# Local attention with its heads in pairs, one head to each half of TensorE's rows or columns

## The edit

In the two score passes each head's matmul is done on its own 64 rows, the two heads of a pair one behind the other in the two halves of TensorE's rows, and the keys are no longer padded with zeros. One mask matmul of 320 columns replaces two. For the weighing the values are the stationary operand (64 columns, the two heads of a pair in the two halves of the columns) and the exponents the moving one. A second set of matmuls with stationary ones makes the sum of the weights, replicated over the 64 rows of the head. The output has features on the partitions, so the transposes back and the copy fall away. VectorE makes the reciprocal of the 256 sums on all partitions and multiplies, once for every pair, and the next but one pair's weighing waits for that. The exponent is one instruction for a pair (2 x 320 columns) and not for a head. The strings of turns are new, to fit the new stages.

```diff
 TURNS = {
...
     "gpsimd": (1,
-        "0010011010010011101001011100100001100111111010000001111110011000010011000111111010000001111110001110"
...
+        "0010011010010011101001011101000010011111101000000111111010100010010001111110100000011111101001101001"
...
@@ -950,11 +950,7 @@
 
 
         LOOK = 192
-        VL = 8 * 65 + 32
-
-        def loc_out(s, qt, h):
-
-            return bank(s, 2 + qt, WIDE, h * 65) if h < 7 else bank(s, 1, WIDE, 320 + qt * WIDE)
+        VL = 8 * 64
 
         HID = ins["L0f_w10"].shape[1] // 2
         HCH = [(c * P, min(P, HID - c * P)) for c in range(-(-HID // P))]
@@ -963,7 +959,7 @@
 
 
 
-            return carve(s, 1024, 2048, TT * VL, 640, 640, 128, 16, 16, 1024, 258)
+            return carve(s, 1024, 1024, TT * VL, 640, 640, 128, 16, 16, 1024, 258)
 
         def shift_scalar(act, step):
 
@@ -1012,66 +1008,77 @@
                         pe.wait_ge(*sig("v_copied", s).next(pe))
                     if pair >= 2:
                         pe.wait_ge(*sig("max_taken", s).next(pe))
+                    at = pair * SEQ
+                    both = [(bank(s, first + hh), slice(64 * hh, 64 * hh + 64)) for hh in range(2)]
+                    for o, q0, k0, n in ((0, 0, 0, P), (P, P, 64, LOOK)):
+                        for d, r in both:
+                            pe.matmul(d[:, o:o + n], qT[r, at + q0:at + q0 + P], kT[r, at + k0:at + k0 + n], start=o == 0, stop=False)
+                    for d, r in both:
+                        last = pe.matmul(d[:, 0:P + LOOK], w["identb"][:], w["band_qk"][:], start=False, stop=True)
+                    last.then_inc(*sig("s_ready", s).up())
+
+            def scores(s, pair):
+
+                qT, kT = loc_buf(s)[0:2]
+                at = pair * SEQ
+                for o, q0, n, kt in ((0, 0, LOOK, 0), (LOOK, P, P, 1)):
                     for hh in range(2):
-                        q, k, at, ka = qT, kT, pair * SEQ, (2 * pair + hh) * SEQ
-                        pe.matmul(bank(s, first + hh, P), q[:, at:at + P], k[:, ka:ka + P], start=True, stop=False)
-                        pe.matmul(bank(s, first + hh, P), w["identb"][:], w["band_qk"][:, 0:P], start=False, stop=True)
-                        pe.matmul(bank(s, first + hh, LOOK, P), q[:, at + P:at + SEQ], k[:, ka + 64:ka + SEQ],
-                                  start=True, stop=False)
-                        last = pe.matmul(bank(s, first + hh, LOOK, P), w["identb"][:], w["band_qk"][:, P:P + LOOK],
-                                         start=False, stop=True)
-                    last.then_inc(*sig("s_ready", s).up())
-            def scores(s, h, part):
-
-
-
-                qT, kT = loc_buf(s)[0:2]
+                        r = slice(64 * hh, 64 * hh + 64)
+                        pe.matmul(bank(s, hh, n, o), kT[r, at + kt * P:at + (kt + 1) * P], qT[r, at + q0:at + q0 + n],
+                                  start=kt == 0, stop=False)
+                for hh in range(2):
+                    pe.matmul(bank(s, hh, LOOK + P), w["identb"][:], w["band_kq"][:], start=False, stop=False)
+
+            def shift_scores(s, pair):
+
                 rows_ = loc_buf(s)[5].bitcast(BF16)
-                at = h // 2 * SEQ
-                for o, q0, n, kt, m in ((0, 0, LOOK, 0, 0), (LOOK, P, P, 1, LOOK)):
-                    d = bank(s, h % 2, n, o)
-                    if part == kt:
-                        pe.matmul(d, kT[:, h * SEQ + kt * P:h * SEQ + (kt + 1) * P], qT[:, at + q0:at + q0 + n],
-                                  start=True, stop=False)
-                        pe.matmul(d, w["identb"][:], w["band_kq"][:, m:m + n], start=False, stop=False)
-                    if part == 1:
-                        last = pe.matmul(d, w["sel3"][:, h, :], rows_[:, q0:q0 + n], start=False, stop=True)
-                if part == 1:
-                    last.then_inc(*sig("st_ready", s).up())
+                for o, q0, n in ((0, 0, LOOK), (LOOK, P, P)):
+                    for hh in range(2):
+                        last = pe.matmul(bank(s, hh, n, o), w["sel3"][:, 2 * pair + hh, :], rows_[:, q0:q0 + n],
+                                         start=False, stop=o == LOOK)
+                last.then_inc(*sig("st_ready", s).up())
 
             for s in (yield start + 31):
                 pe.wait_ge(*sig("max_taken", s).next(pe, 2))
-                scores(s, 0, 0)
-                scores(s, 1, 0)
+                scores(s, 0)
             for s in (yield start + 34):
                 pe.wait_ge(*sig("max_split", s).next(pe))
                 for t in range(TT):
                     last = pe.matmul(bank(s, 3, P, t * P), spare[s][:, t, :], w["identb"][:], start=True, stop=True)
                 last.then_inc(*sig("maxrow_ready", s).up())
 
-            def weigh(s, h):
+            def weigh(s, pair):
+
+                pr = loc_probs(s, pair)
+                v = loc_buf(s)[2]
+                o = bank(s, 2 + pair % 2).rearrange("p (two q) -> p two q", two=2)
+                for part in range(2):
+                    for kt, q0, z, at in ((0, 0, LOOK, 0), (1, P, SEQ, LOOK)):
+                        for hh in range(2):
+                            va = kt * VL + (2 * pair + hh) * 64
+                            last = pe.matmul(o[64 * hh:64 * hh + 64, part, q0:z], v[:, va:va + 64] if part == 0 else ones_sq[:, 0:64],
+                                             pr[:, hh, at:at + z - q0], start=part == 0 and kt == 0, stop=part == 1 and kt == 1, skip_group_check=True)
+                last.then_inc(*sig("o_ready", s).up())
+
+            for s in (yield start + 36):
+                pe.wait_ge(*sig("k_copied", s).next(pe))
+                shift_scores(s, 0)
+            for pair in range(1, 4):
+                for s in (yield start + 36 + 3 * pair):
+                    pe.wait_ge(*sig("exp_done", s).next(pe))
+                    scores(s, pair)
+                    shift_scores(s, pair)
+                    if pair == 3:
+                        pe.wait_ge(*sig("heads_copied", s).next(pe))
+                    weigh(s, pair - 1)
+            for s in (yield start + 48):
                 pe.wait_ge(*sig("exp_done", s).next(pe))
-                pr = loc_probs(s, h // 2)[:, h % 2]
-                v0, v1 = (loc_buf(s)[2][:, kt * VL + h * 65:kt * VL + h * 65 + WIDE] for kt in range(TT))
-                pe.matmul(loc_out(s, 0, h), pr[:, 0:P], v0, start=True, stop=True)
-
-                pe.matmul(loc_out(s, 1, h), pr[:, LOOK:LOOK + P], v1, start=True, stop=True)
-                pe.matmul(loc_out(s, 1, h)[0:64], pr[:, P:LOOK], v0, start=False, stop=True, skip_group_check=True)\
-                    .then_inc(*sig("pv_done" if h < 7 else "o_ready", s).up())
-
-            for h in range(9):
-                for s in (yield start + 36 + 1.5 * h):
-                    if h == 0:
-                        pe.wait_ge(*sig("k_copied", s).next(pe))
-                    if h > 1 and h < 8:
-                        scores(s, h, 0)
-                    if h < 8:
-                        scores(s, h, 1)
-                    if h > 0:
-                        weigh(s, h - 1)
-            yield from turn_tensor(pe, start + 52, lambda s, i: loc_att(s)[:, (i % 2), (i // 2) * P:(i // 2 + 1) * P], n=8)
+                pe.wait_ge(*sig("heads_copied", s).next(pe))
+                weigh(s, 3)
+            for s in (yield start + 54):
+                pe.wait_ge(*sig("heads_copied", s).next(pe))
             yield from out_tensor(pe, start + 54, lambda s, c, t: loc_buf(s)[0][:, c * SEQ + t * P:c * SEQ + (t + 1) * P],
-                       [w[f"L0f_wo{l}"][:, c, :] for c in range(4)], b=2)
+                       [w[f"L0f_wo{l}"][:, c, :] for c in range(4)], b=0, waits="heads_copied")
 
             yield from turn_tensor(pe, start + 57, lambda s, i: inner[s][:, i, :])
             yield from turn_tensor(pe, start + 59, lambda s, i: loc_buf(s)[9][:, i * P:(i + 1) * P], b=1, waits="shift_ready", raises="turned_back")
@@ -1102,10 +1109,6 @@
             at = 3 + pair % 2
             return loc_buf(s)[at][:, 0:2 * 320].rearrange("p (h q) -> p h q", h=2)
 
-        def loc_att(s):
-
-            return loc_buf(s)[8].rearrange("p (t n) -> p t n", t=TT)
-
         def loc_scalar(act, l, start):
             cols = w[f"L0f_cols{l}"]
             yield from shift_scalar(act, start + 0.5)
@@ -1114,37 +1117,23 @@
                     qT, kT, v, a0, a1, rows_, rr, _, sq, _ = loc_buf(s)
                     act.wait_ge(*sig("qkv_made", s).next(act))
                     act.activation(sq[:, 0:1024], psum[s][:, 0:1024], ACT.Square).then_inc(*sig("square_ready", s).up())
-                    if l == 0 and t == 0:
-                        act.wait_ge(*sig("ones_set", s).next(act, 2))
-                    act.activation(v[:, t * VL:t * VL + 520].rearrange("p (h d) -> p h d", h=8)[:, :, 0:64],
-                                   bank(s, 2).rearrange("p (h d) -> p h d", h=8), ACT.Identity)\
```

(83 more changed lines are left out.)

## What the kernel has to compute

```python
def local_attention(q, k, v):          # b, h, n, d; WINDOW = 64, QK_SCALE = 8.0
    b, h, n, d = q.shape
    w = n // WINDOW
    bq = q.reshape(b, h, w, WINDOW, d) * QK_SCALE
    bk = k.reshape(b, h, w, WINDOW, d)
    bv = v.reshape(b, h, w, WINDOW, d)
    bk, bv = (look_around(bk), look_around(bv))      # the window before, and this one
...
    sim = jnp.einsum('bhwid,bhwjd->bhwij', bq, bk)
    mask = (i < j) | (i > j + WINDOW) | (j == -1)
    sim = jnp.where(mask, -jnp.finfo(sim.dtype).max, sim)
    attn = jax.nn.softmax(sim, axis=-1)
    out = jnp.einsum('bhwij,bhwjd->bhwid', attn, bv)
    return out.reshape(b, h, n, d)

def _layer(x, wqkv, qs, ksc, wo, lg, lb, w1, b1, w2, b2):
    h = shift_token(x)
    q, k, v = jnp.split(h @ wqkv, 3, axis=-1)
    q, k, v = (to_heads(q), to_heads(k), to_heads(v))
    q = l2norm(q) * qs
    k = l2norm(k) * ksc
    q, k = rotary_xpos(q, k)
    o = local_attention(q, k, v)
    x = x + o.transpose(0, 2, 1, 3).reshape(b, n, INNER) @ wo
    h = shift_token(x)
...
    a, g = jnp.split(h @ w1 + b1, 2, axis=-1)
    return x + (a * jax.nn.gelu(g, approximate=False)) @ w2 + b2
```

## The kernel as it stood

| | |
|---|---|
| median of 3 runs | 8757.72 us (8728.64 to 8765.78) |
| profiled execution | 8718.18 us, span 8716.4 us |
| TensorE matmul busy | 6120.2 us (70%) |
| TensorE weight load busy | 4504.8 us (52%), overlaps the matmuls |
| VectorE / ScalarE / GpSimd busy | 4579.0 (53%) / 2849.2 (33%) / 1756.5 us (20%) |
| chain that ended last | TensorE 58%, VectorE 26%, ScalarE 10%, GpSimd 3% |

### Its profile

The page is one execution under the profiler, slowest core; times in us unless marked ns, Lnnn a source line. Parts: engine busy times, 40 slices in busy tenths (PEclk is TensorE's granted clock), DMA queues, the critical chain, the costliest instruction groups (busy, mean ns, idle before and its releaser), DMA issues.

```text
span 8716.4 us, 99588 instructions
## 1 busy us (share of the span) xinstructions
PE 6120.2 (70%) x40066; PEld 4504.8 (52%) x40066; DVE 4579.0 (53%) x9577; ACT 2849.2 (33%) x4572; POOL 1756.5 (20%) x1870
## 2 busy tenths in 40 slices
PE   1788737886378874788637896478964788647886
PEld 0566425664256642566425664256643566435664
DVE  5444564435654356543565445654456544565445
ACT  0334313343133331333313333133331333313343
POOL 3220141201421014210142101421014210142101
PEclk7899868998689986899868998689986899868998
DMA  2000000000000000000000000000000000000000
GB/s 80 1 1 1 1 2 1 1 1 1 2 1 1 1 1 2 1 1 1 1 2 1 1 1 1 2 1 1 1 1 2 1 1 1 3 1 1 1 1 2
DMA packets 20367, 27.75 MB, mean 3 GB/s; under 512 B 4416, under 2 KB 16576, under 8 KB 19520
## 3 DMA queue, kind: packets, MB, share of 16 engines
q1 hardware_dynamic: 19904, 21.37, 0.7%
HBM read 19.27 MB, written 2.10 MB: 2 GB/s over the span
## 4 chain that ended last, share of the span: by engine, by line
PE 58%; DVE 26%; ACT 10%; POOL 3%; issue 2%; SPq 0%; DMA 0%; DVEq 0%; POOLq 0%; ACTq 0%
PE psum L412 5%; PE psum L1447 5%; PE psum L1465 5%; PE psum L992 5%; PE psum L724 4%; PE psum L1034 3%; PE psum L394 3%; DVE maxima L878 2%; ACT arena L681 2%; PE psum L779 2%; PE psum L1019 2%; PE psum L1083 2%; PE psum L1059 2%; POOL rstd L372 2%; PE psum L1056 2%
## 5 line engine op out<-in xcount | busy, mean ns | idle before, releaser
L371 POOL TENSOR_SCALAR rstd<-mv 128x2 f32<-128x2 f32 (+3 forms) x496 | 100.9, 203 | 6016.1 <-DVE mv L358 3760.1
L394 PE MATMUL psum<-ident,tok 128*128 128x128 f32 x416 | 109.1, 353 | 866.2 <-DVE tok L501 520.8
L681 ACT ACTIVATE arena<-psum 128x1024 f32<-128x1024 f32 (+1 forms) x512 | 497.1, 971 | 415.0 <-PE psum L801 414.6
L878 DVE TENSOR_REDUCE maxima<-psum 128x4 f32<-128x1024 f32 (+1 forms) x512 | 568.0, 1151 | 31.4 <-PE psum L752 31.1
L394 PEld LDWEIGHTS psum<-ident,tok 128*128 128x128 f32 x416 | 56.9, 171 | 950.3 <-DVE tok L501 531.5
L992 PE MATMUL psum<-L0f_wqkv,arena 128*128 128x512 f32 x768 | 435.7, 712 | 125.9 <-DVE arena L1196 92.9
L1447 PE MATMUL psum<-arena,L1f_w 128*128 128x256 f32 x2048 | 523.6, 380 | 0.0
L1465 PE MATMUL psum<-arena,L1f_w 128*128 128x256 f32 x2048 | 522.2, 379 | 0.0
L1034 PE MATMUL psum<-arena 128*128 128x192 f32 (+1 forms) x2048 | 496.2, 328 | 19.3 <-DVE maxima L1206 19.3
L372 POOL TENSOR_TENSOR rstd<-rstd,minus_half 128x2 f32<-128x2 f32 (+3 forms) x528 | 493.7, 935 | 44.0
L1486 ACT ACTIVATE arena<-psum 128x512 f32<-128x512 f32 x512 | 305.6, 597 | 569.3 <-PE psum L1465 568.0
(11 more groups left out here) (380 smaller groups left out, 14980.7 us busy)
## 6 DMA issues: line engine op xcount, KB each, us to landing
L1f_w<-in_L1f_w SPq DMA_DIRECT2D x2, 2048.0 KB, 10.4
tok<-in_x SPq DMA_DIRECT2D x16, 128.0 KB, 2.2
out<-resid SPq DMA_DIRECT2D x16, 128.0 KB, 1.8
L0f_wqkv<-in_L0f_wqkv SPq DMA_DIRECT2D x2, 768.0 KB, 6.0
place<-in_place SPq DMA_DIRECT2D x1, 1536.0 KB, 8.0
L3b_dec<-in_L3b_dec SPq DMA_DIRECT2D x1, 768.0 KB, 8.1
L0f_w<-in_L0f_w SPq DMA_DIRECT2D x2, 341.0 KB, 6.6
L0a_w<-in_L0a_w SPq DMA_DIRECT2D x2, 256.0 KB, 3.0
```

The costliest lines, as they stand in the source:

```text
L394: last = pe.transpose(psum[s][:, b * BANK + i * P:b * BANK + (i + 1) * P], src(s, i), w["ident"][:])
L681: act.activation(p, src, ACT.Exp, scale=a.scale).then_inc(*sig("exp_done", s).up())
L878: dve.tensor_reduce(maxima[s][:, at:at + 4].rearrange("p (i h) -> p h i", h=2), psum[s][:, first * BANK:(first + 2) * BANK].rearrange("p ( ...
```

## Expected

TensorE was taken as the bound in the local layers: pairs falling from 5.1 to 3.4 us save 435 us, and with a quarter let be lost the gain was put at 340. It predicted 8420 us, range 8240 to 8640.

## Timing with the edit

The edit saved 2.7% of the run time.

The changed kernel takes 8523.85 us (median; 8504.99 to 8525.3) against 8756.7 us; the ratio is 0.9734, 95% interval 0.9709 to 0.976. That is 233 us less, where 337 had been forecast.

A forecast was written before the change was run, and what follows sets the result against it.

The forecast's parts named there:

- small tiles run abreast: Score passes and weighing of the local layers: 64-row or 64-column tiles overlap on TensorE, so a pair takes 3.4 us.
- 0.99 ns a column for f32 on 64 rows: Price of f32 scores, two abreast, taken from eight f32 matmuls of 256 columns, four abreast, in 1.01 us.
- from 5.1 to 3.4 us: TensorE's time for a pair of heads in local layers: first scores 0.9 us after, second scores and weighing 2.5.
- The weighing: Second phase of a pair in local layers: 1280 columns on TensorE, put at 1.27 us.
- The scores: Each of a pair's two score passes: 640 f32 columns in 0.63 us, with masks priced separately.
- The bf16 price of 0.45 ns a column one at a time: Mask matmuls: bf16 at 0.45 a column singly; 640 mask columns of the first scores put at 0.29 us.
- 435: Gain in us over 64 layers of samples, 6.8 us a layer, before the loss.
- the eight transposes back: After the weighing in local layers: their removal comes on top of the gain, with no size given.
- a quarter of the gain was to be lost: Local layers: VectorE's reciprocals, 449 us in all, delay weighing and queued work; the gain left is 340 us.
- The comparison: Second phase of a pair: VectorE's 1.75 us reciprocal plus multiply is about TensorE's 2.5 us.
- The other side: Local layers: no f32 overlap on 64 rows, half of VectorE's added 449 us on the chain, 8980 us; slower 0.07.

## Afterwards

### Why the prediction was right, and where its sum was off

**The cause of the gain.** The forecast was a gain because small tiles run abreast, two heads in the two halves of TensorE's rows or columns. It was right, and this is the main cause of the 233 us: the same matmuls in an order in which neighbours share their half take 9049 us and not 8524, which is slower than the kernel before. Some 95 of those 525 us are for changes of tile shape that this order adds, an estimate at 0.09 us each; without them it would still be slower than before. The scores for the maxima alone, put abreast in the old kernel, gave 136 us by the medians and 77 between profiled executions.

**What two halves cost.** From bf16 matmuls on 64 rows and f32 ones in 32-column tiles elsewhere in the old trace the prediction took 0.99 ns a column for f32 on 64 rows, two abreast. A pair of heads was to fall from 5.1 to 3.4 us and fell to 3.77. The weighing was priced rightly, 1.27 us against 1.24. The scores came out at 0.75 us for 640 columns and not 0.63, and the masks and shifts around them were longer as well. The term that was left out is the change of tile shape: a mask of 320 columns takes 0.15 us to the next start with a full tile behind it and 0.24 us with a 64-row tile. A pair now has five such changes, 0.45 us by that figure, and 0.37 us were missing. The bf16 price of 0.45 ns a column one at a time stood in none of the rows named for it, but is right: 192 mask columns of the kernel before take 0.08 to 0.09 us.

The gain at full clock was still about what was forecast. 1.33 us a pair are 341 us in place of 435, and the eight transposes back, left unpriced, took 0.93 us at full clock and add 60: 400 us. The 5.1 us were read from a head with no change of shape before it, 1.76 us; one right behind another took 1.83, which would make it some 436.

The Trainium skill, "TensorEngine Tiling (Array Packing)", under Key Properties, says that tiles work independently and can load weights and multiply in parallel, and under Theoretical Speedup it gives up to 2x for a dimension of at most 64. The runs agree: 1.48 us apart, 0.75 us abreast for the scores of a pair, where some 0.1 of the 1.48 is the added change of shape, and 1.83 against 1.24 us for the weighing, in which the order apart still lets a part overlap.

**How much of it was to be lost.** This is the term that was off in size: a quarter of the gain was to be lost, to VectorE's reciprocals of 128x256. (A quarter off 435 leaves 326 and not the 340 that was put down.) Of 400 to 436 us only 233 showed, a loss of 42 to 47%, and the reciprocals are the smaller part of it. A copy in their place brought 44 us. The prediction had compared 1.75 us plus the multiply with TensorE's 2.5 us for a pair and called them about equal; they fit below it, and the weighing never waited for the division. The comparison mattered all the same: with the reciprocal made twice, 3.4 us and the multiply against 2.64 us, the kernel took 424 us more for about 434 us of added VectorE work, of which about half was waiting and half TensorE's own work at a lower clock.

**Where the rest went.** In the profiled executions TensorE was idle 82 us more in the local layers, although it had less to do; with the copy for the reciprocal this falls to 29. The pauses that were there before did not shrink with the bursts: for the split maxima TensorE waited 65.6 us, and 60.2 before. The granted clock there fell from 0.914 to 0.888 of full. At the old clock the 2266 us of busy time would be some 64 us shorter, an estimate from those numbers. The clock was a term that the prediction put at nothing.

In the rest of the net, whose code is the same, the clock fell from 0.825 to 0.808 and the seven stretches between local layers and the next round took 40 us more, 38 of them TensorE's busy time. That the clock follows the pauses in the local layers was shown by filling one kind of them with needless matmuls: the clock went up to 0.910, and the time stayed, 8516 us. Why it also fell in the rest of the net stays open. The same seven stretches took 4433 us before and 4473 in the changed kernel, with a copy for the reciprocal as well. With only the scores for the maxima abreast they took 4449, and that kernel has the old turns and none of the new reciprocals; with the changed kernel's matmuls not abreast they took about 4448. So neither the turns nor the reciprocals alone explain it. But these are single executions, and the kernel before scatters by over 50 us as a whole, so differences of some 16 us there may be chance.

**The number.** The range, 8240 to 8640 us, held any gain from 117 to 517 us. That 8524 lies in it owes something to that width.

**The other side.** The strongest way to a slower kernel was that f32 tiles on 64 rows don't overlap, so that TensorE gains nothing, and half of VectorE's added time lands on the end, 8980 us. Made not to overlap, the kernel took 9049 us. The closeness is luck: TensorE did not break even but was busy 365 us more in the local layers than in the old kernel (2947 against 2582), and it was idle less (570 against 597), so VectorE's added time landed nowhere.

### What to carry to other kernels

Where TensorE is the bound and the contraction or the output has 64 rows, put two independent matmuls on the two halves and let them alternate in the queue, instruction by instruction: grouped by head instead, the same instructions took 525 us more here. Keep matmuls of one tile shape together, and count the changes between shapes: each took about 0.09 us. Before VectorE gets more work per step, compare its time for a step with TensorE's new, shorter one: below it the work was nearly free (340 us of it cost 44), above it 434 us of it cost 424, by waits and by the lower clock that came with them. And take less than the gain at full clock into the forecast: with shorter bursts between unchanged pauses the granted clock fell here, and stages that nobody touched got longer.

### What the runs showed of the hardware

- Two f32 tiles of 64 rows on the two halves, alternating in the queue, take as long as one: 0.75 us for the 320 score columns of both heads, 0.74 us for one head alone.
- A change of tile shape costs TensorE about 0.09 us. A bf16 mask of 320 columns takes 0.24 us to the next start before a 64-row tile and 0.15 us before a full one; 192 f32 columns on full tiles take 0.43 us behind a 64-column tile and 0.33 us behind a full one.
- VectorE's reciprocal of 128x256 f32 takes 1.755 us, a copy of the same size 0.425 us: 4.1 times as long.
- With about 100 us more of TensorE work, half of it in a pause, the granted clock of the local layers rose from 0.888 to 0.910 and the kernel took no longer (8516 against 8524 us).
